# A language model tower on one core: split products in f32r, a copied V of the global keys, smaller tiles and another order of stages

### What is the reference?

```python
h = emb[ids] + (lora_A[:, ids] @ lora_B.T) * 2          # R = 16
q, k, v = split(layernorm(h) @ Wqkv + bqkv)
scores = where(|i - j| <= 64, q @ k.T / 4, -inf)
attn_local = softmax(scores) @ v
attn_global = softmax(q @ k[:64].T / 4) @ v[:64]
h = h + ((1 - gate) * attn_local + gate * attn_global) @ Wout + bout
# router on layernorm(h): top 2 of 8 experts with a capacity, each silu(x @ w1) @ w2
```

### What was edited?

Queries, keys and V are made from f32r parts: the transposed activations and the weights are each kept as a rounded value (hi) and a remainder (lo), and each product becomes hi x hi, hi x lo and lo x hi. ScalarE writes the hi part of the activations, VectorE the lo part. The LoRA product keeps its number of matmuls: its 16 rows are stacked three times (rows 0, 32 and 64 of an 80-row operand), and ordinary matmuls against the identity place the three copies where transposes made one before. V of the global keys is made once for 64 keys and copied to the other 64 partitions by a DMA. The global scores are computed in halves of the tokens, 64 x 64 to each half of the partitions, and the global output in tiles of 64 rows by 32 columns. Both banks of psO now hold half of the tokens each, local output in the first half of the bank and global in the second, so both evacuations follow the global group. The order lists of all five engines are new.

```diff
-        wv_sb = keep("wv_sb", [P, KT, D])
+        wv_hi = keep("wv_hi", [P, KT, D], F32R)
+        wv_lo = keep("wv_lo", [P, KT, D], F32R)
         wout_sb = keep("wout_sb", [P, KT, D])
         wg_b = keep("wg_b", [P, D])
         rw_t = keep("rw_t", [P, KT, E])
-        lb_t = keep("lb_t", [R, D])
-        wqk = keep("wqk", [P, KT, 4, P])
+        lb_terms = keep("lb_terms", [LORA, D], F32R)
+        wqk_hi = keep("wqk_hi", [P, KT, 4, P], F32R)
+        wqk_lo = keep("wqk_lo", [P, KT, 4, P], F32R)
...
-                    dve.tensor_copy(lb_t[:, :], psO[0:R, 1, 0:D])
+                    dve.tensor_copy(lb_hi[2 * R:3 * R, :], psO[2 * R:3 * R, 1, 0:D]).then_inc(lb_hi_done, 1)
+                    for rows in (slice(0, R), slice(4 * R, 5 * R)):
+                        dve.tensor_copy(lb_terms[rows, :], psO[rows, 1, 0:D])
+                    dve.wait_ge(lb_hi_done, 1)
+                    dve.tensor_tensor(lb_terms[2 * R:3 * R, :], psO[2 * R:3 * R, 1, 0:D], lb_hi[2 * R:3 * R, :].bitcast(F32), ALU.subtract)
...
+                        if stage == "v0":
+                            sp.wait_ge(v_done, 3 * (s + 1))
+                            sp.dma_start(V0[64:P, :, :], V0[0:64, :, :]).then_inc(v0_in, 16)
...
-                                    last = pe.matmul(psS[64 * a:64 * (a + 1), v, :], KG[0:ALL, 4 * g + 2 * v + a, :],
-                                                     Q[0:ALL, 4 * g + 2 * v + a, :], start=True, stop=True, skip_group_check=True)
+                                    for w in range(2):
+                                        last = pe.matmul(psS[64 * w:64 * (w + 1), v, T // 2 * a:T // 2 * (a + 1)], KG[0:ALL, 4 * g + 2 * v + a, :],
+                                                         Q[0:ALL, 4 * g + 2 * v + a, T // 2 * w:T // 2 * (w + 1)],
+                                                         start=True, stop=True, skip_group_check=True)
                         last.then_inc(st_ready, 1)
 
                     def out_group(s, group):
 
                         g, k = divmod(group, 3)
-                        if g == 0:
+                        if g == 0 and k < 2:
                             pe.wait_ge(v_done, 3 * s + k + 1)
+                        if g == 0 and k == 2:
+                            pe.wait_ge(v0_in, 16 * (s + 1))
                         if k < 2:
                             pe.wait_ge(sel_done, SELECTS * s + 4 * g + 2 * (k + 1))
                         else:
                             pe.wait_ge(exp_done, JOBS * s + 5 * (g + 1))
                         if k == 0:
-                            need(pe, ot_done, 2 * (QUARTERS * s + g) - 1)
-                        if k == 2:
                             need(pe, ot_done, 2 * (QUARTERS * s + g))
                         if k < 2:
                             for j in (2 * k, 2 * k + 1):
                                 lo, hi = edges(j)
-                                for c in range(4):
-                                    last = pe.matmul(psO[32 * c:32 * (c + 1), 0, j * P - 64 + lo:j * P - 64 + hi],
-                                                     V[:, j, 4 * g + c, :], pl[:, c // 2, k, c % 2, j % 2 * WIN + lo:j % 2 * WIN + hi],
-                                                     start=(j == 0), stop=(j == QB - 1), skip_group_check=True)
+                                for w in range(2):
+                                    first, end = max(j * P - 64 + lo, HALF * w), min(j * P - 64 + hi, HALF * (w + 1))
+                                    if first >= end:
+                                        continue
+                                    cols = j % 2 * WIN + first - j * P + 64
+                                    for c in range(4):
+                                        last = pe.matmul(psO[32 * c:32 * (c + 1), w, first - HALF * w:end - HALF * w],
+                                                         V[:, j, 4 * g + c, :], pl[:, c // 2, k, c % 2, cols:cols + end - first],
+                                                         start=(j == w), stop=False, skip_group_check=True)
                         else:
                             for c in range(4):
-                                last = pe.matmul(psO[32 * c:32 * (c + 1), 1, :], V0[:, 4 * g + c, :], pg[:, c // 2, :],
-                                                 start=True, stop=True, skip_group_check=True)
+                                for w in range(2):
+                                    keys = slice(64 * w, 64 * (w + 1))
+                                    last = pe.matmul(psO[32 * c:32 * (c + 1), w, HALF:T], V0[keys, 4 * g + c, :],
+                                                     pg[keys, c // 2, HALF * (c % 2):HALF * (c % 2 + 1)],
+                                                     start=False, stop=True, skip_group_check=True)
                         last.then_inc(pv_ready, 1)
 
                     for stage, arg, s in order("pe"):
                         if stage == "out":
                             out_group(s, arg)
                         if stage == "values":
-                            wv = wv_sb[:, :, :].rearrange("p k (v a d) -> p k a v d", a=2, d=HD)
+                            terms = ((xn_hi, wv_hi), (xn_hi, wv_lo), (xn_lo, wv_hi))
                             pe.wait_ge(xn_t_done, KT * (s + 1))
                             take(key, v_done, 3 * s + arg + 1)
                             if arg < 2:
                                 for j in range(2):
                                     tok = slice((2 * arg + j) * P, (2 * arg + j + 1) * P)
                                     for k in range(KT):
-                                        last = pe.matmul(psX[:, b, j * D:(j + 1) * D], xn_t[:, k, tok], wv_sb[:, k, :],
-                                                         start=(k == 0), stop=(k == KT - 1))
+                                        for n, (x_, w) in enumerate(terms):
+                                            last = pe.matmul(psX[:, b, j * D:(j + 1) * D], x_[:, k, tok], w[:, k, :],
+                                                             start=(k == 0 and n == 0), stop=(k == KT - 1 and n == 2))
                             else:
                                 for k in range(KT):
-                                    for a in range(2):
-                                        last = pe.matmul(psX[64 * a:64 * (a + 1), b, 0:P], xn_t[:, k, 0:64], wv[:, k, a, :, :],
-                                                         start=(k == 0), stop=(k == KT - 1))
+                                    for n, (x_, w) in enumerate(terms):
+                                        last = pe.matmul(psX[0:64, b, 0:D], x_[:, k, 0:64], w[:, k, :],
+                                                         start=(k == 0 and n == 0), stop=(k == KT - 1 and n == 2))
                             last.then_inc(v_ready, 1)
                         if stage == "m_rows":
                             pe.wait_ge(cut_done, QUARTERS * s + arg + 1)
                             pe.wait_ge(rows_in, GATHERS * (s + 1))
                             take(key, la_t_done, s + 1)
                             for q in range(QB):
-                                last = pe.transpose(psX[0:R, b, q * P:(q + 1) * P], la[:, q, :], ident[:, :])
+                                for c in range(0, LORA, 2 * R):
+                                    last = pe.matmul(psX[c:c + R, b, q * P:(q + 1) * P], la[:, q, :], ident[:, :],
+                                                     start=True, stop=True)
                             last.then_inc(la_t_ready, 1)
                         if stage == "lora":
                             pe.wait_ge(la_t_done, s + 1)
                             take(key, h_done, 2 * s + arg + 1)
                             for q in (2 * arg, 2 * arg + 1):
-                                last = pe.matmul(psX[:, b, (q % 2) * D:(q % 2 + 1) * D], la_t[:, q * P:(q + 1) * P],
-                                                 lb_t[:, :], start=True, stop=True)
+                                last = pe.matmul(psX[:, b, (q % 2) * D:(q % 2 + 1) * D], la_terms[:, q * P:(q + 1) * P],
+                                                 lb_terms[:, :], start=True, stop=True)
                             last.then_inc(lora_ready, 1)
                         if stage == "xn_t":
                             pe.wait_ge(xn_done, QB * (s + 1))
                             pe.wait_ge(xn_t_done, KT * (s + 1))
                             take(key, qk_rest_done, 4 * s + arg + 1)
                             for k in range(KT):
-                                last = pe.matmul(psX[:, b, :], wqk[:, k, arg, :], xn_t[:, k, :],
-                                                 start=(k == 0), stop=(k == KT - 1))
+                                for n, (w, x_) in enumerate(((wqk_hi, xn_hi), (wqk_lo, xn_hi), (wqk_hi, xn_lo))):
+                                    last = pe.matmul(psX[:, b, :], w[:, k, arg, :], x_[:, k, :],
```

(64 more changed lines are left out.)

120 lines of the change are left out of this document (57 added, 63 removed).

### What does the profiler show before the change?

How to read it: one execution, slowest core, us unless ns; L and a number is a source line. 1 busy time by engine, 2 the same in 40 slices (tenths; PEclk the granted TensorE clock), 3 DMA queues, 4 the chain that set the end, 5 groups by cost and what they waited for, 6 DMA issues and landing times. The chain is left out here.

```text
span 4111.0 us, 118995 instructions
## 1 busy us (share of the span) xinstructions
PE 3614.8 (88%) x47729; PEld 2890.8 (70%) x47730; DVE 2152.6 (52%) x5393; ACT 1987.3 (48%) x3119; POOL 2316.1 (56%) x2659
## 2 busy tenths in 40 slices
PE   2798889888888888888888875999999998999998
PEld 1455555555555555555555545999999998999998
DVE  4466656656566566665656643343433343443333
ACT  0455555555555555555555633444444443444343
POOL 2466666766667577666676744444444444444443
PEclk7799988989999898988999977999999999999999
DMA  5444444444444344443444413232323232322222
GB/s 119 125 146 115 137 120 130 132 120 133 125 137 129 112 138 120 136 120 115 138 125 136 129 46 95 46 68 46 71 45 67 45 71 51 59 49 46 44 45 40
DMA packets 240809, 397.77 MB, mean 97 GB/s; under 512 B 34692, under 2 KB 148820, under 8 KB 240244
## 3 DMA queue, kind: packets, MB, share of 16 engines
q1 hardware_dynamic: 167908, 299.07, 24.0%
q0 software_dynamic: 70512, 91.16, 12.8%
q10 hardware_dynamic: 1952, 1.31, 0.2%
HBM read 198.55 MB, written 192.88 MB: 95 GB/s over the span
## 5 line engine op out<-in xcount | busy, mean ns | idle before, releaser
L1334 POOL DMA_INDIRECT out_y<-out_t,tok_out x264 | 425.7, 1613 | 771.9 <-DMA out_y<-out_t,tok_out 400.0
L1480 ACT ACTIVATE act<-psS 128x512 f32<-128x512 f32 x528 | 316.5, 600 | 910.4 <-PE psS L1408 895.3
L864 ACT ACTIVATE pl<-psS 128x896 f32<-128x896 f32 x512 | 468.8, 916 | 539.2 <-PE psS L712 359.4
L541 POOL TENSOR_SCALAR_AFFINE_SELECT pl<-pl 128x512 f32<-128x512 f32 x512 | 354.5, 692 | 635.3 <-ACT pl L864 632.6
L951 DVE TENSOR_REDUCE negm<-psS 128x4 f32<-128x640 f32 x512 | 418.1, 817 | 484.1 <-PE psS L686 279.5
L1542 DVE TENSOR_TENSOR h_lo<-act,h_hi 128x512 fp32r<-128x512 f32 x528 | 368.0, 697 | 579.6 <-ACT h_hi L1481 563.2
L1443 PE MATMUL psO<-w_hi,h_hi 128*128 128x256 f32 x2112 | 598.8, 283 | 0.4 <-DVE h_lo L1542 0.4
L1443 PE MATMUL psO<-w_lo,h_hi 128*128 128x256 f32 x2112 | 588.7, 279 | 0.0
L1443 PE MATMUL psO<-w_hi,h_lo 128*128 128x256 f32 x2112 | 587.6, 278 | 0.0
L1408 PE MATMUL psS<-xg_hi,w_hi 128*128 128x256 f32 x1984 | 551.7, 278 | 0.1
L1408 PE MATMUL psS<-xg_hi,w_lo 128*128 128x256 f32 x1984 | 551.4, 278 | 0.0
(11 more groups left out here) (230 smaller groups left out, 7974.2 us busy)
## 6 DMA issues: line engine op xcount, KB each, us to landing
qk_scr<-qk SPq DMA_DIRECT2D x64, 768.0 KB
Q<-qk_scr SPq DMA_DIRECT2D x128, 384.0 KB, 4.0
K<-qk_scr SPq DMA_DIRECT2D x128, 384.0 KB, 4.8
qk_scr<-qk SPq DMA_DIRECT2D x64, 512.0 KB
qk_scr<-qk SPq DMA_DIRECT2D x64, 256.0 KB
h_rows<-held SPq DMA_DIRECT2D x32, 512.0 KB
hb<-h_rows SPq DMA_DIRECT2D x32, 512.0 KB, 4.3
out_y<-h SPq DMA_DIRECT2D x32, 512.0 KB
```

What stands on the lines that cost most here:

```text
L541: pool.affine_select(out=cols[:, :, 0:P], in_=cols[:, :, 0:P], compare_op=ALU.is_ge, fill=0.0, base=0, pattern=[[0, 4], [1, P]], channel_m ...
L864: act.activation(pl[:, v, half, :, lo:hi], psS[:, 0:2, lo:hi], ACT.Exp, scale=SCALE).then_inc(exp_done, 1)
L1334: pool.indirect_dma_start(out=y[:, :], in_=out_t[:, tile.out, s, :], in_offset=None, out_offset=bass.IndirectOffsetOnAxis(ap=tok_out[:, ti ...
L1480: act.activation(act32[:, b, :, 0:cols], src, ACT.Silu)
```

### How fast was the old version?

| | |
|---|---|
| time, median of 3 runs | 4085.91 us (4080.1 to 4090.2) |
| the profiled execution | 4112.86 us, span 4111.0 us |
| TensorE busy | 3614.8 us, 88% of the span |
| VectorE, ScalarE, GpSimd busy | 52%, 48%, 56% |
| mean granted TensorE clock | 0.920 of full speed |
| exponentials of global scores (L868) from 1000 to 1600 us | 33, four per sequence, so 8.25 sequences |

### What was expected?

TensorE was taken to bound the attention part. Savings of 7.8 us per sequence less added work left some 5.8, 185 us over 32 sequences; 70% of it, 130 us, gave 3955 us, range 3885 to 4060.

### Did it help?

Run time went up by 6.0%.

The change made the kernel slower: 4331.05 us (median of 8 runs, 4320.32 to 4341.53) against 4084.82 us (8 runs, 4073.04 to 4094.75) on the same chips. The ratio is 1.060, 95% interval 1.0581 to 1.062.

A forecast was written before the change was run, and what follows sets the result against it.

The forecast's parts named there:

- I count on 70%: Discount on the whole saving of 185 us over 32 sequences, for waits and a lower clock: 130 us expected.
- TensorE bounds the attention part: Attention part: TensorE busy 521.30 of 600 us, other engines 338 to 408; 72.7 us per sequence, 9.5 of them idle.
- queries and keys: Query and key products: eight f32 products of 512 columns become 24 f32r, 7.4 to 5.6 us per sequence, saving 1.8.
- V: V products: eight of 0.59 us become 24 of 0.12, saving 1.8 us per sequence.
- LoRA: LoRA products: four, 2.25 us per sequence, become four of 0.12, saving 1.75.
- global outputs: Global output products, 5.0 us per sequence: tiles of half the rows and columns should halve that, saving 2.5.
- LoRA rows in three copies: Copies of the LoRA rows: 12 ordinary f32 products in place of 4 transposes, about 1 us more per sequence.
- local outputs, global scores: Split local output pieces and doubled weight loads of the global scores: about 1 us more per sequence.
- The clock: Attention part: a less busy TensorE is granted less clock, 0.91 there against 0.98 in the expert part at 97% busy.
- The two evacuations behind the global group: Output groups: both evacuations needed before the successor starts, a round trip the new order must hide.
- The strongest way to the other side: Output groups and extra VectorE step add two 2 us waits per sequence, clock falls to 0.85 (4.5 us): near 4110 us.
- The extra VectorE step: Three subtractions of at most 0.7 us each, about 2 us on VectorE's 46.7 of 72.7 per sequence, not the limit.

### Why was the prediction wrong?

The prediction was 3955 us, faster, with 9 chances in 100 for slower; the kernel took 4331.05 us.

**The main cause.** The new order of stages cost about 170 of the 246 us, and the new code the rest. With the code of before and only the five new lists, the kernel took 4256.97 us against 4086.69, 170 us more; with the new code and the old lists it took 4168.74, 82 us more. Together these are 252 us, near the 246 of the change. With the new lists TensorE more often stands directly behind its own readers, the engines that must read a bank before it may write there again. With the lists alone its idle time grew by 3.1 us a turn (a turn is one sequence), from 9.1, and its busy time by 1.3. TensorE's wait for the maxima ahead of the fifth score product of a quarter went from 4.7 us to 49.8 in 2000 us of the attention part, and its wait for VectorE's mixing ahead of the transposes of the maxima from 2.8 to 44.9 (all idle time there from 21.9 to 45.8), with no product changed. Putting three places of the new lists back (a maximum between query and key products, an exponential away from the next, a mixing step ahead of a maximum) brought the ratio to before from 1.060 to 1.0349, about 100 us. Only 0.6 us a turn of that gain is idle time and 2.3 are busy time, as part of the waits moved to other maxima. Which places hold the rest of the lists' loss was not isolated; the largest wait left is that for exponentials, 109.8 us in 2000 before and after the three places were put back.

**The step that failed: "I count on 70%".** The prediction priced the work that is taken from TensorE, subtracted it from the turn and allowed a discount for waits. It took the old idle time, 9.5 us a sequence, as the base, and gave no term to the new lists, though the diff replaced all five of them; it named the new order only as what must hide a round trip. Idle time went from 9.1 to 15.7 us a turn, which is the whole loss. The saving of 5.8 us a turn did not arrive either: TensorE's busy time is 62.4 us a turn before and after. With the new code under the old lists it was 60.3, so 2.1 us were saved there, and the new lists took them back.

**TensorE bounds the attention part: only half true.** It was the busiest engine (87%), but it was not the limit in the sense that less work gives less time. With the smaller tiles and the moved evacuations alone under the old lists, it worked 1.0 us less a turn, idled 0.7 more, and the time stayed within the measurement (ratio 0.9997 to 1.0049). With the f32r terms alone under the old lists, TensorE worked 2.1 us less a turn, idled 3.1 more, and the kernel took 4145.6 us, 1.25% more than before; there a new VectorE step stood in the way as well. The rows of waits point to the round trip between the score products and their readers: the exponentials have one pair of banks and the maxima another, so a turn has twenty round trips for each, and TensorE's other work fills the gaps between them. No run gave them a second pair, so that this is the limit is argued, not shown.

**The terms of the sum.** From TensorE's busy time of each group, 200 to 2200 us, divided by the turns in it (V without that of the global keys, which went from 0.7 to 0.9):

| per turn | before | after | predicted change | measured |
|---|---|---|---|---|
| queries and keys | 7.4 | 6.1 | -1.8 | -1.3 |
| V | 4.9 | 4.6 | -1.8 | -0.3 |
| LoRA | 2.4 | 0.7 | -1.75 | -1.6 |
| global outputs | 5.1 | 3.3 | -2.5 | -1.9 |
| LoRA rows in three copies | 0.6 | 1.1 | +1 | +0.5 |
| local outputs, global scores | 11.6 | 13.5 | +1 | +1.9 |
| transposes of the mixing | 4.5 | 5.7 | 0 | +1.2 |

LoRA and the query and key products came out near the forecast; the latter cost 0.25 us each for 512 columns, not 0.23. The Trainium skill, FP8 and Floating Point Precision, "TensorE Precision Notes", counts four passes for a true f32 product; if an f32r product is one pass, an estimate from that is three quarters for three in its place, and the trace has 6.1 of 7.4, so 0.82. The mixing transposes are unchanged products and grew with the new lists: with the code of before under those lists they took 5.5 us a turn too. The router's products, also unchanged and not in the table, went from 2.0 to 2.9. The rows of the table add up to -1.5 us; with V of the global keys and the router's products most of that is gone.

V was mis-sized most. The forecast took 0.59 us for an f32 product of 256 columns, a mean over both clocks, and 0.12 for an f32r product, which holds at the full clock only; half of the 0.93 us that 512 columns took would have been 0.46. In the kernel before, V's first four products took 3.19 us in the timeline and the next four 1.99, with these windows around them (clock 0.62 and 1.00):

```profile
1349.80:1353.10 3.30, 3.30 (x21) 2.65 (x17) 0.71 (x5) 2.56 (x4) 2.77 (x5) 0.62 0.15 40
1353.90:1356.00 2.10, 2.10 (x14) 1.54 (x16) 2.10 (x12) 2.07 (x3) 0.22 (x1) 1.00 0.36 88
```

In the kernel after, V's products ran at half the clock in most turns (the median record is 415 ns, where 276 is the shortest; with the same products under the old lists the medians are 279 to 386), for instance here, in its windows (24 products of 256 columns in 5.1 us, clock 0.50, which is 1.2 GHz; and the query and key products after them at 1.00, 2.4 GHz):

```profile
1323.90:1329.00 5.10, 5.10 (x24) 5.10 (x25) 2.47 (x15) 1.64 (x3) 3.08 (x3) 0.50 0.29 33
1335.60:1342.00 6.40, 6.05 (x28) 4.31 (x32) 3.93 (x6) 3.04 (x7) 1.84 (x1) 1.00 0.38 139
```

That is 0.21 us a product instead of 0.12, and over the stretch V's products took 0.19 each, so most of V's saving went there. With the f32r terms alone under the old lists they took 0.16, and V 3.9 us a turn. Just before, from 1314 to 1318 us, TensorE had stood idle four times, for up to 0.6 us. That these stops brought the clock down is read from their order in time and was not tested.

**The clock: it fell, but not simply with the busy share.** The prediction said that a less busy TensorE is granted less clock, and feared 0.85; the mean fell from 0.90 to 0.88. In the kernel with three places of the lists put back TensorE is as little busy as in the change (1597.51 and 1598.06 us of the 2000), and yet the clock was 0.92, and its busy time 2.3 us a turn less for the same products. With the new code under the old lists the clock was 0.88 and the busy time 60.3 us a turn, 2.1 less than in the change. So the mean clock does not give the busy time either: it matters which products fall into the slow stretches, as V's did.

**The two evacuations behind the global group: right that it adds a wait, wrong that it matters.** The strongest way to the other side named two waits of 2 us and a clock of 0.85, and ended near 4110. That sum fits only if the waits are 2 us together; with 2 us each it is 4 + 4.5 - 5.8 = 2.7 us a sequence, near 4170. With the smaller tiles and moved evacuations alone a wait of 1.4 us a turn is there, and the faster global outputs pay for it.

**The extra VectorE step: named, and too small.** With the f32r terms alone its direct wait is 0.8 us a turn. What came with it further on is larger: the wait for maxima grew from 28.3 to 69.2 us in 2000, 1.5 a turn. That the subtractions ahead of the maxima in VectorE's list are the reason is read from the list, not tested by itself. The prediction looked at VectorE's total (46.7 of 72.7 us busy) and concluded that it is not the limit; the total says nothing about a place in its list.

### What carries over to other kernels?

Where engines run fixed lists and share single banks, count for each bank the round trip (write, read, next write) and what the list puts between two writes; the saving of a product is worth little in places where TensorE then waits for that trip anyway, as with the smaller tiles here. Price a new order by itself: run it under the old code, and the new code under the old order, before both are changed at once. And when a stage is moved on one engine, look at what stands behind it in the lists of all others: here three places moved in the old lists, with GpSimd's list left as it was, let GpSimd stand idle for 21 us where it had been 11, behind one late exponential, and TensorE then waited 3 us more; that kernel took 4384.71 us against 4101.97.

### What did the runs show of the hardware?

A product of 256 columns in f32r took 0.12 us at the full clock and 0.21 us at half of it, and the half clock came in a stretch after TensorE had stood idle several times. Where such time falls can move the result as much as the work itself: three kernels with the same products took 62.4, 60.1 and 60.3 us of busy time a turn, at mean clocks of 0.88 (the change), 0.92 (three places of its lists put back) and 0.88 (the old lists).

Half the rows and half the columns did not quite halve the time: the global outputs in 64 x 32 tiles, alone under the old lists, took 3.0 us a turn against 5.1 (0.59), now in twice as many products, at mean clocks of 0.92 and 0.90.
